# GNN and mixture-of-experts block: adjacency built with one sum per block of 128 rows, counts formed in the first diffusion step

**Profiler page.** How to read it: one execution, slowest core, us unless ns; L and a number is a source line. 1 busy time by engine, 2 the same in 40 slices (tenths; PEclk the granted TensorE clock), 3 DMA queues, 4 the chain that set the end, 5 groups by cost and what they waited for, 6 DMA issues and landing times.

```text
span 1051.5 us, 15720 instructions
## 1 busy us (share of the span) xinstructions
PE 908.5 (86%) x4785; PEld 611.8 (58%) x4786; DVE 408.5 (39%) x739; ACT 141.4 (13%) x289; POOL 206.9 (20%) x272
## 2 busy tenths in 40 slices
PE   4967779999899897999999899899837889999991
PEld 2434377877444464776766675667523338747870
DVE  5996075466851221212122212121216875332112
ACT  2102050002100011111111111111111111111110
POOL 1000000000376011111112112111237850020003
PEclk9965559999999899999999999999987999899996
DMA  9999950023344268987789979997946530067965
GB/s 323 395 386 387 384 195 22 1 80 132 118 189 169 66 237 312 373 313 272 245 290 355 389 273 325 347 388 260 345 151 177 163 101 1 1 235 268 365 232 180
DMA packets 74322, 248.21 MB, mean 236 GB/s; under 512 B 13071, under 2 KB 13711, under 8 KB 64416
## 3 DMA queue, kind: packets, MB, share of 16 engines
q1 hardware_dynamic: 53584, 200.08, 52.3%
q0 software_dynamic: 18816, 44.05, 12.5%
q10 hardware_dynamic: 1872, 3.41, 0.8%
HBM read 164.94 MB, written 83.36 MB: 236 GB/s over the span
## 4 chain that ended last, share of the span: by engine, by line
PE 72%; DVE 11%; DMA 8%; issue 6%; POOL 1%; ACT 1%; POOLq 0%; SPq 0%; ACTq 0%; DVEq 0%
PE ps L1191 60%; PE ps L1231 4%; PE ps L1374 4%; DMA ring<-in_we 2%; DMA zone<-sorted_in 2%; DVE xres L1106 2%; DVE zone L838 2%; PE ps L1376 1%; PE ps L1281 1%; DVE heads_mem L838 1%; DMA zone<-slot_out,gki 1%; PE ps L1202 1%; DMA zone<-in_we 1%; DVE ring L838 1%; DMA xres<-in_x 1%
## 5 line engine op out<-in xcount | busy, mean ns | idle before, releaser
L1191 PE MATMUL ps<-zone 128*128 128x128 f32 (+4 forms) x1198 | 218.7, 368 | 29.8 <-DVE zone L800 14.8
L1191 PEld LDWEIGHTS ps<-zone 128*128 128x128 f32 (+1 forms) x1198 | 146.2, 176 | 87.3 <-issue 74.0
L542 POOL DMA_DIRECT2D slot_out<-xnT x128 | 73.7, 576 | 365.1 <-ACT xnT L601 358.4
L1191 PE MATMUL ps<-ring,zone 128*64 128x256 f32 (+1 forms) x568 | 104.5, 432 | 8.2 <-issue 7.2
L1033 DVE TENSOR_TENSOR zone<-zone,ps 128x256 f32<-128x256 f32 (+1 forms) x49 | 23.0, 470 | 223.0 <-ACT zone L669 223.0
L1191 PE MATMUL ps<-zone,ring 128*128 128x128 f32 (+1 forms) x704 | 100.5, 303 | 3.8 <-DMA ring<-in_we 2.9
L535 POOL DMA_INDIRECT slot_in<-xn,dki x48 | 47.3, 985 | 283.9 <-issue 283.9
L1191 PEld LDWEIGHTS ps<-zone,ring 128*128 128x128 f32 x704 | 97.3, 197 | 7.6 <-issue 7.3
L1022 DVE COPY zone<-ps 128x512 f32<-128x512 f32 (+1 forms) x77 | 58.0, 753 | 86.3 <-PE ps L1374 45.0
L1191 PE MATMUL ps<-cur_hi,S 128*128 128x512 f32 x192 | 77.6, 404 | 9.9 <-issue 5.3
L601 ACT ACTIVATE xnT<-ps 128x512 f32<-128x512 f32 (+1 forms) x109 | 59.2, 543 | 179.2 <-PE ps L1191 119.5
(11 more groups left out here) (229 smaller groups left out, 892.7 us busy)
## 6 DMA issues: line engine op xcount, KB each, us to landing
ring<-in_we SPq DMA_DIRECT2D x39, 1536.0 KB, 8.7
zone<-in_we SPq DMA_DIRECT2D x32, 1536.0 KB, 8.9
slot_in<-zone SPq DMA_DIRECT2D x1, 24576.0 KB, 68.7
slot_out<-zone SPq DMA_DIRECT2D x1, 16384.0 KB, 110.8
zone<-slot_in SPq DMA_DIRECT2D x36, 256.0 KB, 7.5
spare<-in_we SPq DMA_DIRECT2D x6, 1536.0 KB, 8.0
slot_out<-xnT POOLq DMA_DIRECT2D x54, 128.0 KB, 6.4
zone<-slot_in SPq DMA_DIRECT2D x46, 128.0 KB, 7.4
```

The lines of the kernel that those rows point to most:

```text
L542: pool.dma_start(rows_, src).then_inc(o_stored[u], 16)
L1191: return t_.matmul(o, l, r, start=start, stop=stop)
```

**Old kernel.**

| | before |
|---|---|
| median of 3 runs (lowest, highest) | 1050.84 us (1048.99, 1058.47) |
| profiled execution, its own time | 1053.11 us |
| span of the profiled execution | 1051.5 us |
| PE busy | 908.5 us (86%) |
| DVE busy | 408.5 us (39%) |
| ACT busy | 141.4 us (13%) |
| mean granted TensorE clock | 0.922 |
| chain that ended last | PE 72%; DVE 11%; DMA 8%; issue 6% |

**Computes.**

```python
h = x @ W + b
adj = jnp.zeros((N, N)); adj = adj.at[row, col].set(1.0); adj = adj.at[col, row].set(1.0)
adj = adj + jnp.eye(N)
adj = adj / jnp.maximum(adj.sum(axis=1, keepdims=True), 1.0)
out = diffusion_weights[0] * h
cur = h
for i in range(3):
    cur = adj @ cur
    out = out + diffusion_weights[i + 1] * cur
return relu(out)
...
# second graph layer, on the same edges
sums = segment_sum(beta[dst], src); counts = segment_sum(ones, src)
gamma = sums / counts[:, None]
```

**Modification.** VectorE makes the sum of counts and transposed counts in one operation over both banks, into the memory of mT (both_ways); ScalarE reads it there and writes the sign to S. The copies into mT are gone: in the first diffusion step VectorE subtracts the counts from the sum, block by block, which leaves the transposed counts in mT. The transposes wait for the banks that each block needs instead of all, and for sum_ready instead of adj_ready. The first diffusion step waits for its blocks of S one at a time. SyncE starts the first two expert weights after the last subtraction (mt_ready), not after the last sign.

```diff
--- before.py
+++ after.py
@@ -143,6 +143,7 @@
         oh_key = [w.bitcast(BF16).rearrange("p (c n) -> p c n", c=EC) for w in key_words]
         hd_lo = heads_mem[:, 0:4096].bitcast(BF16).rearrange("p (b n) -> p b n", b=NB)
         hd_key = [heads_mem[:, 4096 + 2048 * h:6144 + 2048 * h].bitcast(BF16).rearrange("p (b n) -> p b n", b=NB) for h in range(2)]
+        both_ways = heads_mem[:].rearrange("p (a n) -> p a n", a=NT)
         backT = [back0[:], cur1_lo[:].rearrange("p i d -> p (i d)").rearrange("p (b n) -> p b n", b=HS)]
 
         pair_f = zone[:, 16384:16640].rearrange("p (t c) -> p t c", t=2)
@@ -209,7 +210,7 @@
         viol_ready, edges_final, cols_done = sem("viol_ready"), sem("edges_final"), sem("cols_done")
         vrow_ready, vsum_done, pairf_ready, words_ready, cnt_ready = [
             sem(n) for n in ("vrow_ready", "vsum_done", "pairf_ready", "words_ready", "cnt_ready")]
-        sum_ready, cnt_copied = sem("sum_ready"), sem("cnt_copied")
+        sum_ready, mt_ready = sem("sum_ready"), sem("mt_ready")
         g_dma, g_step, g_go = sem("g_dma"), sem("g_step"), sem("g_go")
         ld_x = [sem(f"ld_x{h}") for h in range(2)]
         ld_edge, ld_w0, ld_bc, ld_small = [sem(f"ld_{n}") for n in ("edge", "w0", "bc", "small")]
@@ -330,7 +331,7 @@
             for t in range(TS, T1):
                 sp.dma_start(sorted_out[t * P:(t + 1) * P, :], zeros[:, 0:D]).then_inc(zeroed, 16)
 
-            sp.wait_ge(adj_ready, NT)
+            sp.wait_ge(mt_ready, NT)
             for u in range(2):
                 sp.dma_start(weights(u, 0), we0[u]).then_inc(w_ready[u], 16)
 
@@ -631,16 +632,9 @@
                 nc.scalar.activation(xn[:, i, :], xn[:, i, :], ACT.Copy, scale=dwb[:, 0:1]).then_inc(h_term, 1)
             evac_back(1)
 
-            def copy_counts(a):
-                sc.wait_ge(mt_done, a + 1)
-                copy(mT[:, a, 0:512], ps[:, 2 * (a % 4), :]).then_inc(cnt_copied, 1)
-
-            copy_counts(0)
             for a in range(NT):
-                if a < NT - 1:
-                    copy_counts(a + 1)
                 sc.wait_ge(sum_ready, a + 1)
-                nc.scalar.activation(S[:, a, :], S[:, a, :].bitcast(F32), ACT.Sign, accum_out=rsum[:, a:a + 1]).then_inc(adj_ready, 1)
+                nc.scalar.activation(S[:, a, :], both_ways[:, a, :], ACT.Sign, accum_out=rsum[:, a:a + 1]).then_inc(adj_ready, 1)
             evac_transposes(1)
 
 
@@ -889,14 +883,17 @@
                 v.tensor_tensor(cur0_lo[:, i, :], xn[:, i, :], cur0_hi[:, i, :].bitcast(F32), ALU.subtract).then_inc(h_lo, 1)
             evac_back(1)
 
+            def back_rows(a):
+                return backT[a // HS][:, a % HS, :].bitcast(F32)
+
             def counts_and_sum(a):
                 ve.wait_ge(mt_done, a + 1)
                 q = 2 * (a % 4)
-                back = backT[a // HS][:, a % HS, :].bitcast(F32)
-                v.tensor_copy(mT[:, a, 512:1024], ps[:, q + 1, :])
-                v.tensor_tensor(S[:, a, 512:1024], ps[:, q + 1, :], back[:, 512:1024], ALU.add)
-                ve.wait_ge(cnt_copied, a + 1)
-                v.tensor_tensor(S[:, a, 0:512], ps[:, q, :], back[:, 0:512], ALU.add).then_inc(sum_ready, 1)
+                v.tensor_tensor(both_ways[:, a, :].rearrange("p (b n) -> p b n", b=2), ps[:, q:q + 2, :],
+                                back_rows(a).rearrange("p (b n) -> p b n", b=2), ALU.add).then_inc(sum_ready, 1)
+
+            def counts_alone(a):
+                v.tensor_tensor(mT[:, a, :], both_ways[:, a, :], back_rows(a), ALU.subtract).then_inc(mt_ready, 1)
 
             counts_and_sum(0)
             for a in range(NT):
@@ -915,6 +912,12 @@
             ve.wait_ge(zeroed, ZEROED)
             for t in range(STEPS):
                 for m in range(NT):
+                    if t == 0:
+
+                        a = m // 2 + HS * (1 - m % 2)
+                        ve.wait_ge(adj_ready, a + 1)
+                        counts_alone(a)
+                        ve.wait_ge(mt_ready, m + 1)
                     ve.wait_ge(s_done, t * NT + m + 1)
                     if t < STEPS - 1:
                         hi, lo = cur[(t + 1) % 2]
@@ -1270,13 +1273,22 @@
                 last = chunks(1, j, loaded)
             last.then_inc(m_done, 1)
 
-            pe.wait_ge(m_evac_a, NT)
-            pe.wait_ge(m_evac_v, NT)
+            def bank_evacuated(b):
+
+                if b % 2:
+                    pe.wait_ge(m_evac_v, NT // 2 + b // 2 + 1)
+                else:
+                    pe.wait_ge(m_evac_a, NT // 2 + b // 2 + 1)
+
             for a in range(NT):
-                if a >= 4:
-                    pe.wait_ge(adj_ready, a - 3)
-
                 q = 2 * (a % 4)
+                if a < 4:
+                    for b in sorted({q, q + 1, a}):
+                        bank_evacuated(b)
+                else:
+                    bank_evacuated(a)
+                    pe.wait_ge(sum_ready, a - 3)
+
                 for b in range(NT):
                     last = t_.matmul(ps[:, q + b // HS, b % HS * P:(b % HS + 1) * P], backT[b // HS][:, b % HS, a * P:(a + 1) * P], identr[:],
                                      start=True, stop=True, skip_group_check=True)
@@ -1292,13 +1304,17 @@
 
 
             pe.wait_ge(ld_small, 32)
-            pe.wait_ge(s_ready, NT)
             pe.wait_ge(h_lo, NT)
+            pe.wait_ge(sum_ready, 5)
             for t in range(STEPS):
                 if t >= 1:
                     pe.wait_ge(s_evac, t * NT)
                 for m in range(NT):
+                    if t == 0 and m == 2:
+                        pe.wait_ge(sum_ready, NT)
                     for k in range(NT):
+                        if t == 0 and m == 0:
+                            pe.wait_ge(s_ready, k + 1)
                         for part in range(2):
                             last = mm(ps[:, m, :], S[:, k, m * P:(m + 1) * P], cur[t % 2][part][:, k, :], k + part == 0, k + part == NT)
                     last.then_inc(s_done, 1)
@@ -1338,6 +1354,7 @@
             last.then_inc(rank_done, 1)
             shared(1)
 
+            pe.wait_ge(mt_ready, NT)
             for h in range(2):
                 for b in range(NT):
                     last = mm(ps[0:2, h, :], onesr[:], mT[:, b, h * 512:(h + 1) * 512], b == 0, b == NT - 1)
```

**Predicted.** The prediction took VectorE to set the end where the change acts, and TensorE to become the limit after it. Its terms, 5.35 + 1.9 = 7.25 us less, gave 1043.6 us, range 1039.5 to 1048.5.

**Effect.** The edit saved 0.7% of the run time.

| | before | after |
|---|---|---|
| median (lowest to highest of 20 runs) | 1053.83 us (1048.48 to 1058.47) | 1046.07 us (1042.29 to 1053.29) |
| ratio, 95% interval | | 0.993 (0.9912 to 0.9947) |
| profiled execution, its own time | 1053.11 us | 1043.53 us |
| its span | 1051.5 us | 1041.8 us |
| PE / DVE / ACT busy | 908.5 / 408.5 / 141.4 us | 906.3 / 413.6 / 137.1 us |

The change makes the kernel 0.7% faster: 7.4 us of 1053.83, with an interval of 5.6 to 9.3 us. TensorE has the same work; VectorE has 5.1 us more, ScalarE 4.3 us less. A profile shows one execution, and the executions of one kernel in the table lie up to 11 us apart, so the stage of the change is read from the traces and the effect on the whole from the medians.

What follows compares the result with a forecast made beforehand.

Steps and rivals of the forecast that it cites:

- TensorE's wait of 5.35 us between the transposes and the first diffusion product goes: Between last transpose and first diffusion step: TensorE's idle time until the last block of S is ready goes, 5.35 us.
- VectorE sets the end, and the joined sum makes TensorE the limit: Sums and transposes: VectorE's block falls from about 2.3 us to 1.5 to 1.6 us, under TensorE's 1.74 us.
- the 14 products on the seven other blocks: First diffusion step: TensorE has 14 products on seven earlier blocks of S, 0.43 us each at half clock, 6 us.
- shortened chain of 2.7 us: Behind the last transposes: the last sum, sign and diagonal take about 1.3 + 1.1 + 0.3 = 2.7 us.
- The transposes start 1.9 us earlier: Start of the transposes: waiting for the first copied banks, not the last, gives about three quarters of 2.49 us, 1.9 us.
- The subtraction costs 1.2 us a bank and just fits: First diffusion step: VectorE's new subtraction takes about 1.2 us a bank, in all about 3.4 us against TensorE's 3.65 us.
- The prediction's way to a slower kernel: First diffusion step: subtraction with waits takes 2 us or more a bank, VectorE falls 0.5 us a bank behind; 1053 us.
- The clock rises 3 us into the diffusion, as before: Diffusion: TensorE's clock rises 3 us into it as in the kernel before, only earlier in the run.
- The gain is handed on by the stages behind: Stages behind the change: all 7.25 us saved are on the path and are handed on to the end.

**Why the prediction had the right time and gave credit to the wrong part.**

The main cause of the measured outcome, 1053.83 to 1046.07 us, is that TensorE waits for less, not that VectorE does less. With the new waits alone, VectorE's old three operations a block and its backlog in place, the first product of the diffusion came 14.52 us after the first copy of the last banks, as against 14.53 us with the whole change and 21.86 us before; measured together on one chip, the waits alone took 0.9912 (0.988 to 0.9944) and the whole change 0.9907 (0.988 to 0.9935) of the time before. In earlier and separate measurements it was 0.9963 (0.9944 to 0.9982) and 0.993 (0.9912 to 0.9947); that gap of 3 us has nothing behind it in the traces of the stage, where the two kernels are 0.3 to 0.5 us apart at the end of the first step.

Why the waits suffice is seen in the kernel before, where the last block of S is finished by this operation:

```profile
150.09 0.29 DVE L907 TENSOR_TENSOR S<-S,ident 128x128 fp32r<-128x128 f32 x1 [1.01 <-ACT S L643]
```

It ends at 150.38 us, 5.24 us behind the last transpose (145.14), and TensorE has about as much work on the seven blocks that it has by then.

- **TensorE's wait of 5.35 us between the transposes and the first diffusion product goes: right.** The changed kernel's chain goes from 64 transposes (13.88 us) straight to 128 products. With nothing but the block-by-block wait for S put into the kernel before, the first product came 5.54 us earlier and the time was 0.995 (0.9921 to 0.9978) of before.
- **VectorE sets the end, and the joined sum makes TensorE the limit: the step that failed.** The prediction took it that VectorE had to be relieved, by one sum over both banks in place of two sums and a copy, for TensorE's wait to go. As a size it was right: the joined sum was put at 1.2 to 1.3 us and took 1.22 us, and VectorE indeed began to wait for the transposes. As a cause it was not needed. The prediction set the 14 products on the seven other blocks, 6 us at half clock, against its shortened chain of 2.7 us behind the last transpose (sum, sign, diagonal), and did not see that the 5.24 us of the kernel before fit too. They fit closely: with the new waits alone the clock rose before the 14 products were through, so that they took 5.4 us, and TensorE's weight load for the 15th stalled for 0.37 us (0.47 us in another trace). The new sums with the old waits cut the idle time from 5.35 to 2.87 us and left the kernel at 0.9991 (0.9974 to 1.0007) of before.
- **The transposes start 1.9 us earlier: right.** The time from the first copy to the first transpose went from 131.25 - 128.62 = 2.63 us to 130.06 - 129.22 = 0.84 us, 1.79 us.
- **The subtraction costs 1.2 us a bank and just fits: right.** It took 1.22 us, and 0.30 of 3.63 us a bank stayed idle. The prediction's way to a slower kernel was a subtraction of 2 us or more a bank, which would leave VectorE behind TensorE. With the subtraction done twice, which puts VectorE 0.86 us a bank behind, a bank took 4.49 us, the step ended 6.49 us later, and the kernel took 1.0026 (0.9999 to 1.0053) of before: all of the gain was gone. The Trainium skill, page "VectorE: DVE Perf Modes", section "The perf-mode tier table (the rule you actually need)", says that a float32 tensor_tensor runs at the basic rate wherever its operands lie; the trace agrees, with 1224 ns for the sum out of PSUM and 1215 to 1218 ns for the subtraction in SBUF.
- **The clock rises 3 us into the diffusion, as before: a bit off.** Counted from the first product, it stayed at half (1.2 GHz) for about 3.9 us, where it had been about 3.3 us, so 7.33 us gained to the first product are 6.97 us at the end of the first step. The Trainium skill, page "TensorE: Matmul & The Clock Gate", section "Part 1: The HAM clock gate (the "warmup" mystery)", says that the number of slow products at the start differs from run to run; the traces agree: the changed kernel rose after 3.9 us in one execution and 4.3 us in another, and across the kernels here, whose products are the same, it was 3.0 to 5.1 us.
- **The gain is handed on by the stages behind: right.** From VectorE's first copy of the last banks to the router's logits (its first operation on them), behind all three diffusion steps, it was 258.31 - 128.62 = 129.69 us and is 251.92 - 129.22 = 122.70 us, 6.99 us less. The spans of the two profiled executions differ by 9.7 us. Of the other 2.7 us, the part ahead of the first copy took 0.6 us more and the part behind the logits 3.3 us less; the edits take no work away there, and the difference is within the spread of 10 to 11 us that the executions of each of the two kernels show.

The sum was 7.25 us; measured were 7.4 us (5.6 to 9.3). The two terms of the sum, 5.35 and 1.9 us, measured 5.54 and 1.79 us in the traces, and the clock took 0.36 us back. That sum and median agree to 0.2 us is luck, as the interval is 3.7 us wide.

**What to carry to other kernels.**

When an engine stands idle until all blocks of an operand are ready, first compare the time of the products it could do on the blocks that it has with the time by which the last block is late: if the products take at least as long, a wait per block takes the whole idle time away, and making the producer faster adds next to nothing. Reckon the products at the clock that they will run at: here 6 us at half clock were 5.4 us in the trace. Test the parts of such a change apart: here the wait for S, split by block, held 5.5 of the 7.3 us to the first product, and the larger rewrite of the sums, which also filled VectorE to within 0.3 us a bank of becoming the limit, held some tenths. Two savings on one wait do not add up: to the first product the new sums alone gained 2.5 us, the new waits alone 7.3 us, and both together 7.3 us.

**What the runs showed of the hardware.**

- TensorE's clock stayed at half through 13.9 us of gapless 128-column transposes, and rose 3.0 to 5.1 us after the 512-column products began, whether TensorE had stood idle for 5.35 us ahead of them (before) or not at all (after). The stretch of the transposes after the change, PE busy 13.84 of 13.90 us with a clock of 0.50:

```profile
130.00:143.90 13.90, 13.84 (x65) 13.87 (x66) 11.47 (x16) 8.55 (x16) 0.00 (x0) 0.50 0.59 221
```

- The moment of the rise moved the end of the step by 0.9 us between two kernels with the same products (3.3 us at half speed behind the first product, and 5.1 us), as much as a small edit is worth.
